# A two-layer image kernel: edge copies moved from GpSimd to ScalarE, PSUM shared out anew, and two GpSimd steps swapped

**Profiler page.** One profiled execution on the slowest core, in us unless ns is written; L12 is line 12 of the kernel. 1 busy time (PEld: TensorE's weight loads), 2 busy tenths in 40 slices (PEclk: granted clock), 3 DMA queues, 4 the chain that ended last, 5 costly groups with the idle time before them and its releaser, 6 DMA issues. The chain is left out here.

```text
span 6348.7 us, 129369 instructions
## 1 busy us (share of the span) xinstructions
PE 5378.3 (85%) x49268; PEld 4931.3 (78%) x49268; DVE 4475.9 (71%) x5411; ACT 4072.0 (64%) x5384; POOL 4575.2 (72%) x3864
## 2 busy tenths in 40 slices
PE   6689999999999999999852688888888888888887
PEld 5578888888888888888752578887888788888887
DVE  7367777777777777777735977666667667676653
ACT  5677777777777777777512455565555555555554
POOL 0148888888888888888875977777777677777641
PEclk8899999999999999999955899999999999999999
DMA  5457777777777777777654599999999999999987
GB/s 129 128 161 229 229 235 229 226 232 230 230 228 233 229 229 230 232 229 216 182 159 119 146 256 264 256 260 260 262 263 266 258 262 271 265 266 257 255 244 212
DMA packets 1239102, 1438.98 MB, mean 227 GB/s; under 512 B 142960, under 2 KB 1025396, under 8 KB 1238516
## 3 DMA queue, kind: packets, MB, share of 16 engines
q1 hardware_dynamic: 1238516, 1431.07, 79.3%
HBM read 999.09 MB, written 431.64 MB: 225 GB/s over the span
## 5 line engine op out<-in xcount | busy, mean ns | idle before, releaser
L1296 PE MATMUL psC<-wide,xhl 128*128 128x256 bf16 x6144 | 1050.5, 282 | 50.8 <-DMA wide<-toeplitz_wide 38.0
L1226 POOL TENSOR_TENSOR stage<-stage,nrow 128x1024 f32<-128x1024 f32 x240 | 620.7, 2586 | 370.6 <-DMA stage<-x_by_block_row 348.3
L1293 PE MATMUL psC<-wide,xhl 128*128 128x192 bf16 x6144 | 873.6, 252 | 0.0
L1243 POOL COPY down<-xhl 48x448 f32<-48x448 f32 x512 | 507.1, 990 | 454.7 <-PE psC L1302 355.0
L1387 ACT ACTIVATE xhl<-psC 128x512 f32<-128x512 f32 x512 | 303.1, 598 | 652.2 <-PE psC L1302 650.6
L1494 DVE SCALAR_TENSOR_TENSOR xhl<-xhl,psC 128x512 f32<-128x512 f32 x512 | 347.1, 680 | 453.8 <-ACT xhl L1387 453.5
L1293 PEld LDWEIGHTS psC<-wide,xhl 128*128 128x128 bf16 x6144 | 644.6, 116 | 17.6
L1302 PE MATMUL psC<-narrow,down 128*128 128x96 bf16 x6144 | 532.9, 211 | 146.4 <-POOL down L1246 90.9
L1402 ACT ACTIVATE hT<-psH 128x512 f32<-128x512 f32 x512 | 304.8, 595 | 543.0 <-PE psH L1338 542.8
L852 POOL TENSOR_TENSOR y<-y,grow 128x1024 f32<-128x1024 f32 x256 | 606.0, 2367 | 61.9 <-DVE y L686 61.9
L1296 PEld LDWEIGHTS psC<-wide,xhl 128*128 128x128 bf16 x6144 | 595.9, 116 | 64.6 <-issue 51.6
(11 more groups left out here) (178 smaller groups left out, 14120.0 us busy)
## 6 DMA issues: line engine op xcount, KB each, us to landing
wide<-toeplitz_wide SPq DMA_DIRECT2D x1024, 140.0 KB, 5.7
xa<-in_x SPq DMA_DIRECT2D x256, 512.0 KB, 4.7
xb<-in_x SPq DMA_DIRECT2D x256, 512.0 KB, 3.9
xc<-in_x SPq DMA_DIRECT2D x256, 512.0 KB, 4.5
x_rows<-xc SPq DMA_DIRECT2D x256, 512.0 KB
res<-x_rows SPq DMA_DIRECT2D x256, 512.0 KB, 8.8
out<-res SPq DMA_DIRECT2D x256, 512.0 KB, 8.0
stage<-x_by_block_row SPq DMA_DIRECT2D x225, 512.0 KB, 8.7
```

The costliest lines, as they stand in the source:

```text
L1226: nc.gpsimd.tensor_tensor(v, v, nrow[:, 0:1, :].to_broadcast([P, NP_, C]), ALU.mult).then_inc(s_scaled, 1)
L1243: nc.gpsimd.tensor_copy(dst[lo, :, :, 0:last], src[lo, :, 0:NQ, CW:])
L1293: nc.tensor.matmul(dst[:, :, :, 2:], lhs, tab[:, :, 32 + part * 12:44 + part * 12], start=False, stop=False)
L1296: nc.tensor.matmul(dst, lhs, tab[:, :, part * 16:part * 16 + 16], start=(n == 0), stop=False)
```

**Old kernel.**

| | before |
|---|---|
| median of 3 runs | 6369.22 us (6368.95 to 6383.7) |
| profiled execution | 6350.43 us, span 6348.7 us |
| busy over the span | PE 85%, DVE 71%, ACT 64%, POOL 72% |
| 1500 to 1900 us (first layer) | PE 376.3 us busy, POOL 339.7, DMA share 0.76 |
| 3700 to 4100, 4500 to 4900, 5300 to 5700 us (second layer) | PE 341.7, 341.4, 340.4 us busy; DMA share 0.97, 0.94, 0.98 |
| GpSimd's narrow copies L1244, L1246, 3300 to 3600 us (second layer's first image) | 920 and 854 ns each |
| the same, 4500 to 4900 us | 565 and 452 ns each |
| PE idle ahead of the narrow matmuls L1302, whole span | 146.4 us, of it 90.9 for POOL down L1246 |

**Computes.**

```python
# x: (16, 128, 128, 128) float32, NHWC; _gn is a group norm over 32 groups
# layer 0: linear attention over the 16,384 pixels of an image, 4 heads of 32
q = softmax(q, axis=-2) * scale        # over the 32 channels of a head
k = softmax(k, axis=-1)                # over the pixels
out = einsum('bhde,bhdn->bhen', einsum('bhdn,bhen->bhde', k, v), q)
x = x + layer_norm(out @ w_out + b_out) * g_ln + b_ln
# layer 1: two circular 7x7 depthwise convolutions (value b, gate gB), a gate gA at the corner pixels,
# 8 steps of h = c*h + v, then a 128x128 projection
b_t = conv(x, B) * sigmoid(conv(x, gB))
h = exp(log_h after 8 steps)           # from softplus(b_t) and the gates
x = x + h @ W_out + b_out
```

**Patch.** In the first layer GpSimd scales the queries before it adds the residual. In the second layer two of the four copies of a block (48x64 words each, the last block column of the lower rows) go to ScalarE, which does them on the bfloat16 pairs behind the tanh of the block two earlier; the convolution has two PSUM pairs psC in place of three, and psH and psO get two buffers each. The tokens of the corner windows use the new buffers.

```diff
@@ first layer, GpSimd @@
-                        pool.wait_ge(s_yg, gc - 1)
-                        pool.wait_ge(s_xc[m % 4], owner * (4 * NCH) + m // 4 * 16 + 16)
-                        v = xc[m % 4][:, :, 0:C]
-                        nc.gpsimd.tensor_tensor(v, v, y[:], ALU.add).then_inc(s_x1, 1)
                     if live(img, gb - 1):
                         pool.wait_ge(s_qinv, gb)
...
                         nc.gpsimd.tensor_tensor(qv, qv, iv, ALU.mult).then_inc(s_qn, 1)
+                    if live(img, gc - 2):
+                        pool.wait_ge(s_yg, gc - 1)
+                        pool.wait_ge(s_xc[m % 4], owner * (4 * NCH) + m // 4 * 16 + 16)
+                        v = xc[m % 4][:, :, 0:C]
+                        nc.gpsimd.tensor_tensor(v, v, y[:], ALU.add).then_inc(s_x1, 1)
@@ second layer @@
-    WR, NR, DR, CR = 3, 2, 2, 3
+    WR, NR, DR, CR, OR = 3, 2, 2, 2, 2
-        psH = ps("psH", [C, HS, P])
-        psO = ps("psO", [P, HS * C])
+        psH = [ps(f"psH{k}", [C, HS, P]) for k in range(OR)]
+        psO = [ps(f"psO{k}", [P, HS * C]) for k in range(OR)]
@@ move_down, GpSimd @@
                 nc.gpsimd.tensor_copy(dst[lo, :, :, 0:last], src[lo, :, 0:NQ, CW:])
-                nc.gpsimd.tensor_copy(dst[lo, :, :, last:], src[lo, :, 0:NQ, 0:CW])
-                nc.gpsimd.tensor_copy(dst[hi, :, :, 0:last], src[lo, :, 1:NQ + 1, CW:])
-                nc.gpsimd.tensor_copy(dst[hi, :, :, last:], src[lo, :, 1:NQ + 1, 0:CW]).then_inc(s_down, 1)
+                nc.gpsimd.tensor_copy(dst[hi, :, :, 0:last], src[lo, :, 1:NQ + 1, CW:]).then_inc(s_down, 1)
@@ conv_first, TensorE @@
-                count = img * NBLK + wide_before(blk) + 1
+                count = img * NBLK + blk - CR + 1
                 if known(count):
                     pe.wait_ge(s_prod, count)
@@ conv_second, TensorE @@
                 pe.wait_ge(s_down, img * NBLK + blk + 1)
+                pe.wait_ge(s_edge, img * NBLK + blk + 1)
@@ turn and project, TensorE @@
-                count = oi * HR + t
+                count = oi * HR + t - OR + 1
                 if known(count):
                     pe.wait_ge(ht_evac, count)      # project: s_added
@@ ScalarE @@
+            def edge_down(img, par, blk):
+                act.wait_ge(s_chain, 3)
+                if blk == 0:
+                    act.wait_ge(s_wrap, img + 1)
+                    act.wait_ge(xl_done, img * NST + NST)
+                lo, hi = slice(0, NARROW_J), slice(64, 64 + NARROW_J)
+                last = (NP_ - 1) * CB
+                src = xhl[par][:, blk].rearrange("p a (q f) e -> p a q (f e)", q=NQ + 1)
+                dst = down[:, blk % DR].rearrange("p a (q f) e -> p a q (f e)", q=NQ)
+                nc.scalar.copy(dst[lo, :, :, last:], src[lo, :, 0:NQ, 0:CB])
+                nc.scalar.copy(dst[hi, :, :, last:], src[lo, :, 1:NQ + 1, 0:CB]).then_inc(s_edge, 1)
...
                             gate(img, par, blk)
+                            if blk + DR < NBLK:
+                                edge_down(img, par, blk + DR)
+                            elif has_stage:
+                                edge_down(img + 1, 1 - par, blk + DR - NBLK)
```

More of the change, by code:

```diff
@@ L994, in layer1 @@
         s_down = sem("d_down")
+        s_edge = sem("d_down_edge")
         s_go = sem("d_down_begun")
@@ L1038, in psT @@
         def psT(k):
-            return (psH[:], psO[:].rearrange("p (s c) -> p s c", c=C),
-                    psC[2][:, 0:2].rearrange("p c v m -> p (c v) m"),
-                    psC[2][:, 2:4].rearrange("p c v m -> p (c v) m"))[k]
+            return (psH[0][:], psO[0][:].rearrange("p (s c) -> p s c", c=C),
+                    psH[1][:], psO[1][:].rearrange("p (s c) -> p s c", c=C))[k]
         FIX = {HT - 3 + y - (NP_ - 1) * BR if y < 3 else y - 3: (NP_ - 1 if y < 3 else 0, y) for y in range(KS)}
@@ L1337, in turn @@
                 for s in range(HS):
-                    mm = nc.tensor.transpose(psH[:, s, :], hv[:, :, t * HS + s], ident[:])
+                    mm = nc.tensor.transpose(psH[t % OR][:, s, :], hv[:, :, t * HS + s], ident[:])
                 mm.then_inc(ht_ready, 1)
@@ L1344, in project @@
                     pe.wait_ge(s_fixed, oi * NFIX + fixes(t))
-                count = oi * HR + t
+                count = oi * HR + t - OR + 1
                 if known(count):
                     pe.wait_ge(s_added, count)
-                nc.tensor.matmul(psO[:].rearrange("p (s c) -> p s c", c=C), ones3[:],
+                nc.tensor.matmul(psO[t % OR][:].rearrange("p (s c) -> p s c", c=C), ones3[:],
                                  bias_k[:].to_broadcast([P, HS, C]), start=True, stop=False)
                 for s in range(HS):
-                    mm = nc.tensor.matmul(psO[:, s * C:(s + 1) * C], hT[:, t % 2, s * P:(s + 1) * P], w[:],
+                    mm = nc.tensor.matmul(psO[t % OR][:, s * C:(s + 1) * C], hT[:, t % 2, s * P:(s + 1) * P], w[:],
                                           start=False, stop=(s == HS - 1))
@@ L1401, in evacuate @@
                     act.wait_ge(o_ready, count)
-                nc.scalar.activation(hT[:, t % 2, :], psH[:].rearrange("p s m -> p (s m)"), ACT.Copy,
+                nc.scalar.activation(hT[:, t % 2, :], psH[t % OR][:].rearrange("p s m -> p (s m)"), ACT.Copy,
                                      bias=A_FREE * H_EPS, scale=A_FREE).then_inc(ht_evac, 1)
@@ L1448, in _ @@
                 window(i)
+            for blk in range(DR):
+                edge_down(0, 0, blk)
             image(0, 0, True, False, True)
@@ L1554, in add @@
                 part = res[:, k, (t % 2) * HS * C:(t % 2 + 1) * HS * C]
-                nc.vector.tensor_tensor(part, psO[:], part, ALU.add).then_inc(s_added, 1)
+                nc.vector.tensor_tensor(part, psO[t % OR][:], part, ALU.add).then_inc(s_added, 1)
             def image(img, par, has_conv, has_out, has_stage):
```

**Estimate beforehand.** The prediction gave each stretch its own limit: GpSimd's query scaling, GpSimd's shifted rows, then psH/psO waits against nearly full DMA engines. Terms of -80, -30 and -35 us made -145 us: 6,225 us, likely between 6,150 and 6,310.

**Outcome.** The edit saved 1.1% of the run time.

The changed kernel takes 6302.28 us in the median of four runs (6291.73 to 6331.87) against 6371.78 us before: a ratio of 0.9891 with a 95% interval of 0.9863 to 0.992, about 69 us less. In a second series it came to 6307.19 us, ratio 0.9887 (0.987 to 0.9904). The direction is as forecast; the size is about half of the 145 us.

The account below looks back on a forecast made before the run.

Parts of the forecast that it names:

- The first layer: First layer: scaling queries before the residual ends the turn's wait; 0.3 us kept per chunk, times 256: -80 us.
- The first image of the second layer: There TensorE waits for GpSimd's shifted rows; two copies leaving GpSimd free 57 us, partly hidden by VectorE's corner taps and start-up: -30 us.
- The remaining images: Second layer after its first image: second psH and psO remove waits, but DMA engines and two convolution pairs limit this: -35 us.
- 105 us: Remaining images: waits for residual add and evacuation that second psH and psO take away, over some 2,500 us.
- The slower way: Second layer: with two pairs TensorE waits out one 2.62 us softplus maximum per four blocks, +335 us; slower by over 0.3%: 0.07.

**Why the prediction was half right.**

The direction was right; two of its three terms were not, and the third came near by more than its own reasons.

**The main cause of the gain** is the second buffer each for psH and psO. With the PSUM shared out anew alone, and nothing else, the kernel took 6304.04 us (ratio 0.9901), as fast as the whole change (6302 to 6307 us); with two pairs psC alone it gained nothing (6379.39 us, ratio 1.0013). Which of the two second buffers gives more was not tried. From 3700 to 6100 us the waits at the turn and the projection fell from 243.9 to 16.8 us, but those at the convolution's matmuls rose from 114.5 to 315.8, so little of this became time. About 20 us of the gain comes from behind the last image's first tanh, where little else but turns and projections is left in the end: 239.2 to 240.5 us in four traces with one buffer each, three pairs and all copies on GpSimd, 217.4 to 221.5 in seven with two.

**The first layer: -80 us forecast, -14 us measured** with the swap alone (6364.94 against 6375.93 us, ratio 0.9978). The step that failed is the loop from one gram matmul over the reciprocal, the scaling and the residual to the next: about 11.0 us, read off one step, set against a mean of 11.3 and applied to all 256. Two things were left out. First, steps of two kinds alternate. The forecast read its loop off the short kind, which took 10.80 us already before, the long one 11.89; with the swap they take 10.98 and 11.34. The long one stays long because VectorE scales y, which waits for GpSimd's inverse root, ahead of the maximum, the sum and the reciprocal in its queue. The reciprocal then ends 7.15 us after the gram instead of 6.78, and queries and residual stand behind it one after the other. That leaves 11.16 us per chunk instead of 11.34: 0.18 in place of 0.3. Second, at an image's boundary VectorE has the sums and folds ahead of the reciprocal, and the residual, which before ran meanwhile, now waits with the queries. The two boundary steps grew by 1.13 and 0.73 us, so an image took 184.9 us against 185.6, or 186.6 where one further step took 12.6 us in place of 11.0. With the old order put back at just these two steps an image took 183.5 us and the kernel about 39 us less than before (ratio 0.9938): the boundary had taken some 25 us. The traces show the same: the second layer's first tanh starts at 3470 to 3475 us in seven kernels with the old order, at 3460 to 3464 us in five with the swap, and at 3433 and 3434 us in two with the swap but for the boundary steps.

**The first image of the second layer: -30 us forecast, about 1 us measured** (194.8 to 194.1 us). The step that failed is that TensorE waits there for GpSimd, with VectorE hiding only a part. The copies did leave GpSimd, and TensorE's 63.5 us of waits for GpSimd vanished from 175 us of that image, but 65.6 us of waits for VectorE's product came in their place: VectorE went from 157.89 to 169.57 us busy. The forecast had named VectorE's corner taps as hiding a part; they hid all of it. With 48 of the 49 taps reduced to 16 columns the image fell to 161.4 us.

**The remaining images: -35 us forecast, about -50 us measured** for the second layer's change alone (6316.03 us, ratio 0.9919). The forecast kept 35 of 105 us without a sum, and about 20 us of what was measured lie in the stretch behind the last image's first tanh, which it had not named; so the nearness is in part luck. That full DMA engines and two psC pairs would take much of the 105 us back was right, though two holders were mixed. With the wide loads reduced to a quarter, so that the DMA share fell from 0.97 to 0.77, the change was worth 119 us instead of 69; the waits for the narrow table fell from 192 to 2 us of 2200, and those for VectorE's product rose from 46.6 to 136 us. So both take the gain back, the one behind the other.

**The copies themselves bring nothing.** With PSUM changed and all four copies left on GpSimd, TensorE waited 225.6 us of 2400 ahead of the narrow matmuls, 151.5 of them for GpSimd. With two copies on ScalarE it waited 222.6 us, 205.9 of them for the narrow table. On the kernel before, the ScalarE copies alone cost 54 us (6429.98 us, ratio 1.0094), and as much when moved behind the evacuation (6429.43 us). A steady image took 4.4 and 4.2 us longer there than the mean of three traces with the old second layer; 2.3 and 3.7 us of that are the same matmuls taking longer, at a granted clock of 0.94 and 0.93 against 0.96 to 0.97, and the rest is idle time. Why the clock was granted lower stays open. With two psH the kernels with and without the copies differ by 0.0018 in ratio, less than the intervals; if anything the copies cost there too (173.0 to 174.0 us for a steady image in four traces with them, 171.3 and 172.5 in two without).

**The slower way** that the forecast priced at 6,595 us, a wait of one softplus for every four blocks, did not come: with two psC pairs alone the kernel took 6379.39 us, ratio 1.0013 (0.9998 to 1.0028).

**What to carry to other kernels.**

Before an operation is moved ahead of another in one queue, read what its input waits for in every kind of step, the boundary too: what was pushed back now waits for the same input, and a reorder can pay inside the loop and lose at its edges. When the wait that ends last has another only slightly earlier (here the narrow table behind GpSimd's copies, or VectorE's product behind both), taking the first away only renames it, so price a removed wait by the gap to the next one. Where two loops share TensorE, look at a second PSUM buffer for the short loop, whose steps wait for one another: here it was worth some 60 us, and the long loop's third buffer about 8, if anything.

**What the runs showed of the hardware.**

VectorE's and GpSimd's operations stretched each other. In the first image of the changed kernel (timeline: start, duration, engine, line):

```profile
3544.26 2.29 DVE L1522 TENSOR_TENSOR xhl<-xhl,ubuf 128x2048 f32<-128x2048 f32 x1
...
3545.12 3.66 POOL L1227 TENSOR_TENSOR stage<-stage,nrow 128x1024 f32<-128x1024 f32 x1 [3.58 <-DMA stage<-x_by_block_row]
...
3546.46 3.40 DVE L1496 TENSOR_TENSOR stage<-stage,nrow 128x1024 f32<-128x1024 f32 x1
...
3555.32 1.21 DVE L1496 TENSOR_TENSOR stage<-stage,nrow 128x1024 f32<-128x1024 f32 x1
```

and in a steady image:

```profile
4600.88 2.36 POOL L1227 TENSOR_TENSOR stage<-stage,nrow 128x1024 f32<-128x1024 f32 x1 [2.67 <-DMA stage<-x_by_block_row]
```

GpSimd's multiplication began while VectorE's L1522 was running and ended 2.23 us behind that one's end: 3.66 us where the same operation took 2.36 us at 4601 us. VectorE's addition, begun 1.34 us into GpSimd's multiplication, ended 1.08 us behind it: 3.40 us where the same operation took 1.21 us at 3555 us. Over 3480 to 3655 us its mean was 2.29 us, in the steady images 1.27; this is a part of how VectorE became the limit of that image when GpSimd was relieved. The product, which has one of its inputs in PSUM, stayed at 0.68 us in both. The Trainium skill says under "SBUF — State Buffer", section "SBUF: two separate sides", that a VectorE operation with two SBUF inputs and a GpSimd operation that reads SBUF share one pair of ports under an exclusive lock, and that the second one waits for the whole of the first. By that rule, the trace agrees: the addition's 3.40 us are 2.3 us left of GpSimd's operation and about 1.1 us of its own.

Taking two of four copies from GpSimd made the two that stayed slower: from 3700 to 6100 us the means of the two wide copies rose from 989 and 746 ns to 1077 and 985 ns, so a block's copies fell from 2.75 to 2.06 us and not to 1.74. The trace shows what goes with it. A wide copy that met no VectorE operation took 0.55 to 0.57 us in both kernels. Those that overlapped a VectorE operation with two SBUF inputs took 1.08 to 1.52 us in the mean, and they became more: 218 and 141 of 441 before, 233 of 444 and 252 of 445 in the changed kernel. A longer copy also has more time to meet one, so which comes first is not shown.
